# Gated grid convolution over 32 images: x in four whole slots, s in a ring of thirds, and a new order of work on all engines

**Profiler page.** One profiled execution on the slowest core, in us unless ns is written; L12 is line 12 of the kernel. 1 busy time (PEld: TensorE's weight loads), 2 busy tenths in 40 slices (PEclk: granted clock), 3 DMA queues, 4 the chain that ended last, 5 costly groups with the idle time before them and its releaser, 6 DMA issues.

```text
span 826.0 us, 7899 instructions
## 1 busy us (share of the span) xinstructions
PE 729.9 (88%) x1860; PEld 336.4 (41%) x1860; DVE 709.6 (86%) x832; ACT 665.0 (81%) x1031; POOL 388.0 (47%) x529
## 2 busy tenths in 40 slices
PE   1399999999999999999999999999999999999996
PEld 0244444444444444444444444444444444444442
DVE  5478999999899999989999998999999889999871
ACT  2788888889788888878888987888888788898763
POOL 3324554455454445455445545445545534545520
PEclk9999999999999999999999999999999999999998
DMA  9938999999899999989999998999999999999355
GB/s 359 430 161 334 401 391 402 390 389 382 351 400 405 392 381 386 384 365 407 384 392 381 388 383 364 407 387 389 382 387 402 392 367 382 388 378 392 154 229 229
DMA packets 28556, 302.82 MB, mean 367 GB/s; under 512 B 3296, under 2 KB 3936, under 8 KB 3936
## 3 DMA queue, kind: packets, MB, share of 16 engines
q1 hardware_dynamic: 28512, 302.33, 90.3%
HBM read 151.32 MB, written 150.99 MB: 366 GB/s over the span
## 4 chain that ended last, share of the span: by engine, by line
PE 78%; issue 9%; ACT 8%; DMA 3%; DVE 2%; SPq 0%; DVEq 0%; ACTq 0%
PE ps L669 52%; PE ps L672 20%; ACT junk L266 4%; DMA x_ring<-in_x 3%; ACT w_scaled L311 2%; PE ps_gate L644 2%; PE ps_gate L649 2%; PE ps_mean L633 1%; ACT hidden L301 1%; ACT expz L305 1%; DVE gate L560 1%; DVE scale L562 1%; DVE expz L558 1%; PE ps_gate L639 1%; PE ps_gate L621 0%
## 5 line engine op out<-in xcount | busy, mean ns | idle before, releaser
L669 PE MATMUL ps<-s_buf,w_scaled 128*128 128x512 f32 x1152 | 554.5, 610 | 0.0
L669 PEld LDWEIGHTS ps<-s_buf,w_scaled 128*128 128x128 f32 x1152 | 216.0, 194 | 238.7 <-issue 238.7
L266 ACT ACTIVATE junk<-x_ring,shift 128x1536 bf16<-128x1536 f32 x192 | 300.7, 1566 | 3.1
L332 ACT ACTIVATE x_ring<-ps,bias 128x1024 f32<-128x1024 f32 x192 | 212.4, 1106 | 61.5 <-PE ps L672 58.6
L508 DVE TENSOR_TENSOR s_buf<-s_buf,x_ring 128x1425 f32<-128x1425 f32 (+2 forms) x96 | 214.2, 2231 | 0.2 <-issue 0.2
L497 DVE SCALAR_TENSOR_TENSOR s_buf<-x_ring 128x2976 f32<-128x2976 f32 x64 | 213.5, 3336 | 0.3 <-DMA x_ring<-in_x 0.3
L672 PE MATMUL ps<-x_ring,w_plus_eye 128*128 128x512 f32 x384 | 196.1, 592 | 0.0
L451 POOL TENSOR_TENSOR s_buf<-s_buf,edge 128x64 f32<-128x64 f32 x32 | 101.7, 3178 | 156.7 <-DVE s_buf L508 156.7
L523 DVE SCALAR_TENSOR_TENSOR x_ring<-ps,bias,x_ring 128x1024 f32<-128x1024 f32 x96 | 123.1, 1282 | 24.7 <-PE ps L669 24.6
L672 PEld LDWEIGHTS ps<-x_ring,w_plus_eye 128*128 128x128 f32 x384 | 73.0, 190 | 91.8 <-issue 91.8
L516 DVE SCALAR_TENSOR_TENSOR s_buf<-x_ring 128x3072 f32<-128x3072 f32 x32 | 107.2, 3349 | 0.3 <-DMA x_ring<-in_x 0.3
(11 more groups left out here) (51 smaller groups left out, 355.3 us busy)
## 6 DMA issues: line engine op xcount, KB each, us to landing
x_ring<-in_x SPq DMA_DIRECT2D x96, 1536.0 KB, 11.0
out<-x_ring SPq DMA_DIRECT2D x96, 1536.0 KB, 6.1
fc<-in_fc SPq DMA_DIRECT2D x2, 64.0 KB, 11.0
mean_mix<-in_mean_mix SPq DMA_DIRECT2D x1, 64.0 KB, 12.1
gcn_w<-in_gcn_w SPq DMA_DIRECT2D x1, 64.0 KB, 11.7
eye<-in_eye SPq DMA_DIRECT2D x1, 64.0 KB, 11.4
gcn_b<-in_gcn_b SPq DMA_DIRECT2D x1, 0.5 KB, 12.0
```

Source lines behind the costliest of these rows:

```text
L266: nc.scalar.activation(junk[:, :], x_third(t, h // 2, h % 2 * HPIX, HPIX), ACT.Square, bias=of(shift, t), accum_out=stat(t, SQUARES + h)). ...
L332: nc.scalar.activation(x_chunk(t, q), ps_chunk(q), ACT.Identity, bias=of(bias, t)).then_inc(act_took, 1)
L669: last = nc.tensor.matmul(bank, w_scaled[t % 2][:, :], s_flat(t, pixel, BANK), start=kind != SEEDED, stop=kind != MIXED, skip_group_check= ...
```

**Timings so far.**

| | us |
|---|---|
| median of 3 runs | 826.65 (826.15 to 827.42) |
| profiled execution, its own time | 827.75 |
| its span | 826.0 |
| busy TensorE / VectorE / ScalarE / GpSimd | 729.9 / 709.6 / 665.0 / 388.0 |
| x third, issue to landing (median) | 11.0 |
| store of a third, issue to landing (median) | 6.1 |

**Task.**

```python
def reference(x, w_fc1, w_fc2, gcn_w, gcn_b):      # x: 32 images, 128 channels, 96 x 96 pixels, fp32
    v = group_norm(x, groups=32)                    # mean and variance of 4 channels x 9216 pixels
    y = sigmoid(relu(v.mean((2, 3)) @ w_fc1.T) @ w_fc2.T)    # one gate per image and channel
    xw = (v * y[:, :, None, None]) @ gcn_w          # over channels, at each pixel
    agg = sum over {pixel, its upper, its left neighbour} of norm * xw   # norm from the degrees
    return x + agg + gcn_b
```

**Modification.** x now stands in four slots of whole images, s in a ring of five thirds. The parameters are issued by ScalarE's queue and no longer behind x, mean_mix with a semaphore of its own; the first third arrives in two halves. The difference of two end pixels moves from ScalarE to GpSimd, the row copies at the ring's seam are gone, two row sums become one instruction in most images, and one small product with rstd is folded into others. The order of work changes on VectorE, ScalarE, TensorE and GpSimd. The last image runs its chunks in natural order, has VectorE add x instead of the mixed kind's extra products, and stores its last third in three parts.

```diff
-    RING = 11
+    SLOTS = 4
+    S_THIRDS = 5
+    def order(t):
+        return range(CHUNKS) if t == LAST else (0, 1, 6, 2, 3, 7, 4, 5, 8)
+    def kind(t, q):
+        return ADDED if t == LAST and q % KINDS == MIXED else q % KINDS
...
         def _(sp):
             def load(t, j):
-                n = t * THIRDS + j
-                if t:
-                    sp.wait_ge(x_in[j], 16 * t)
-                if n >= RING:
-                    before, third = divmod(n - RING, THIRDS)
-                    sp.wait_ge(out_stored[third], 16 * (before + 1))
+                if t >= SLOTS:
+                    sp.wait_ge(out_stored[j], 16 * (t - SLOTS + 1))
...
+            FIRST = TPIX // 2
+            sp.dma_start(x_third(0, 0, 0, FIRST), x_dram[0, :, 0:FIRST]).then_inc(first_rows_in, 16)
+            sp.dma_start(x_third(0, 0, FIRST, TPIX - FIRST), x_dram[0, :, FIRST:TPIX]).then_inc(x_in[0][0], 16)
...
-                store(t, 2)
+                store(t, 2, PER_THIRD if t == LAST else 1)
...
         def _(act):
+            act.dma_start(mean_mix[:, :], mean_mix_dram).then_inc(mean_mix_in, 16)
+            for dst, src in ((fc1, fc1_dram), (fc2, fc2_dram), (gcn_w, gcn_w_dram), (gcn_b, gcn_b_dram), (eye, eye_dram)):
+                act.dma_start(dst[:, :], src).then_inc(params_in, 16)
...
-                    copy_rows(t + 1)
-                    square(t + 1, 1)
-                take(t, 0)
-                seed(t, 3)
+                    take(t, 0)
+                    seed(t, 3)
                     square(t + 1, 2)
-                take(t, 2)
                     square(t + 1, 3)
-                take(t, 3)
-                seed(t, 6)
-                    take_ends(t + 1)
+                    take(t, 2)
+                    take(t, 3)
+                    seed(t, 6)
                     square(t + 1, 4)
-                take(t, 5)
                     square(t + 1, 5)
-                take(t, 6)
+                    take(t, 5)
                     take_moments(t + 1)
+                    if later:
+                        take_shift(t + 2)
+                    guess_rstd(t + 1)
+                    take(t, 6)
+                    take_hidden(t + 1)
                     seed(t + 1, 0)
-                    guess_rstd(t + 1)
-                    take_shift(t + 2)
-                    square(t + 2, 0)
-                    take_hidden(t + 1)
                     exp_gate(t + 1)
+                    if later:
+                        square(t + 2, 0)
                     scale_weights(t + 1)
-                take(t, 8)
+                    take(t, 8)
+                    if later:
+                        square(t + 2, 1)
                     take_bias(t + 1)
...
         def _(pool):
+            def ends(t):
...
                     fix_top(t + 1)
+                    fix_bottom_right(t + 1)
...
         def _(dve):
             def add_up(t, j):
                 if t >= 2:
-                    dve.wait_ge(chunk_mixed, (t - 2) * CHUNKS + (4, 8)[j])
+                    dve.wait_ge(chunk_mixed, (t - 2) * CHUNKS + (8, CHUNKS)[j])
...
             def add_up_and_left(t):
-                if t >= 2:
-                    dve.wait_ge(chunk_mixed, (t - 1) * CHUNKS)
+                if t:
+                    dve.wait_ge(chunk_mixed, (t - 1) * CHUNKS + 4)
...
+            for t in range(LAST):
+                add_up(t + 1, 0)
+                sum_rows(t + 1)
+                start_top(t + 1)
                 take(t, 1)
+                add_up(t + 1, 1)
+                add_up_and_left(t + 1)
                 take(t, 4)
-                    add_up_and_left(t + 1)
-                    sum_row(t + 1, H - 1)
-                    sum_row(t + 2, 0)
-                    start_top(t + 1)
-                    take_dev(t + 1)
-                    take_var(t + 1)
-                    end_top(t + 1)
-                    refine_rstd(t + 1)
+                take_var(t + 1)
+                take_dev(t + 1)
+                refine_rstd(t + 1)
+                end_top(t + 1)
                 take(t, 7)
+                scale_gate(t + 1)
+                add_left(t + 1, 1, 0, TROWS)
+            add_x_in_last()
...
         def _(pe):
-                if t + 1 < IMAGES:
-                    after[(7, 0)] = [lambda: mix_stats(t + 1)]
-                    if t + 2 < IMAGES:
-                        after[(7, 1)] = [lambda: mix_shift(t + 2)]
-                    after[(8, 1)] = [lambda: mix_hidden(t + 1), lambda: mix_gate(t + 1), lambda: mix_bias(t + 1)]
+                if t < LAST:
+                    after[6, 0] = lambda: mix_stats(t + 1)
+                    after[7, 1] = lambda: mix_hidden(t + 1)
+                    after[8, 0] = lambda: mix_gate(t + 1)
+                    after[8, 1] = lambda: mix_bias(t + 1)
+                if t + 2 < IMAGES:
+                    after[5, 1] = lambda: mix_shift(t + 2)
```

More of the change, by code:

```diff
@@ L47, in gated_grid_gcn @@
     SEEDED, ADDED, MIXED = range(KINDS)
-    ORDER = (0, 1, 6, 2, 3, 7, 4, 5, 8)
-    CHUNKS = len(ORDER)
+    CHUNKS = PIX // CPIX
+    PER_THIRD = CHUNKS // THIRDS
+    LAST = IMAGES - 1
     K_EDGE = float(np.sqrt(1.5) - 1.0)
     K_CORNER = float(np.sqrt(4.5) - 1.5)
-    ROW_0, T0, T1, T2, ROW_95, ENDS, SQUARES = range(7)
+    ROW_0, T0, T1, T2, ENDS, ROW_95, SQUARES = range(7)
     SUMS = SQUARES
@@ L56, in gated_grid_gcn, with taken @@
     STATS = EPS_COLUMN + 1
[L58 to L63, removed]
+    def order(t):
+        return range(CHUNKS) if t == LAST else (0, 1, 6, 2, 3, 7, 4, 5, 8)
+    def kind(t, q):
+        return ADDED if t == LAST and q % KINDS == MIXED else q % KINDS
+    def taken(t, q, by_dve):
+        return (t * (CHUNKS // KINDS) * (1 if by_dve else 2)
+                + sum((kind(t, p) == ADDED) == by_dve for p in range(q + 1)))
     ctx = ExitStack()
@@ L71, in sem @@
             return ctx.enter_context(nc.semaphore(name))
-        x_ring = sb("x_ring", [CH, W + RING * TPIX])
-        s_buf = [sb(f"s_buf{n}", [CH, PIX]) for n in range(2)]
+        x_slots = sb("x_slots", [CH, SLOTS * PIX])
+        s_ring = sb("s_ring", [CH, S_THIRDS * TPIX])
         junk = sb("junk", [CH, HPIX], bf16)
@@ L114, in gated_grid_gcn @@
         MIXED_SHIFT, MIXED_HIDDEN, MIXED_GATE, MIXED_BIAS = range(4)
+        mean_mix_in = sem("mean_mix_in")
         params_in = sem("params_in")
-        x_in = [sem(f"x_in{j}") for j in range(THIRDS)]
+        first_rows_in = sem("first_rows_in")
+        x_in = [[sem(f"x_in{n}_{j}") for j in range(THIRDS)] for n in range(SLOTS)]
         out_stored = [sem(f"out_stored{j}") for j in range(THIRDS)]
         eps_set = sem("eps_set")
-        row_0_summed = sem("row_0_summed")
+        rows_summed = sem("rows_summed")
         first_summed = sem("first_summed")
@@ L154, in gated_grid_gcn, with x_rows, wait_x, s_third @@
         dve_took = sem("dve_took")
-        N_PARAMS = 6 * 16
-        def place(t, j):
-            return (t * THIRDS + j) % RING
+        N_PARAMS = 5 * 16
         def x_third(t, j, first, n):
[L163 to L188, removed]
+            at = t % SLOTS * PIX + j * TPIX + first
+            return x_slots[:, at:at + n]
+        def x_rows(t, row, n):
+            return x_third(t, 0, row * W, n * W).rearrange("p (r w) -> p r w", w=W)
+        def wait_x(engine, t, j):
+            engine.wait_ge(x_in[t % SLOTS][j], 16 * (t // SLOTS + 1))
+        def s_third(t, j, first, n):
+            at = (t * THIRDS + j) % S_THIRDS * TPIX + first
+            return s_ring[:, at:at + n]
+        def s_rows(t, j, row, n):
+            return s_third(t, j, row * W, n * W).rearrange("p (r w) -> p r w", w=W)
         def ps_chunk(q):
@@ L193, in x_chunk, with wait_taken, place_before, third_at @@
         def x_chunk(t, q):
-            return x_third(t, ORDER[q] // THIRDS, ORDER[q] % THIRDS * CPIX, CPIX)
+            return x_third(t, 0, order(t)[q] * CPIX, CPIX)
+        def wait_taken(engine, t, q):
+            by_dve = kind(t, q) == ADDED
+            engine.wait_ge(dve_took if by_dve else act_took, taken(t, q, by_dve))
+        def place_before(t, q):
+            return (t, q - KINDS) if q >= KINDS else (t - 1, q - KINDS + CHUNKS)
+        def third_at(t, j):
+            return [q for q in range(CHUNKS) if order(t)[q] // PER_THIRD == j]
         def of(buf, t):
@@ L221, in _ @@
[L221 to L231, removed]
@@ L233, in _ @@
-            loads = ((n // THIRDS, n % THIRDS) for n in range(THIRDS, IMAGES * THIRDS))
+                if t >= SLOTS:
+                    sp.wait_ge(out_stored[j], 16 * (t - SLOTS + 1))
+                sp.dma_start(x_third(t, j, 0, TPIX),
+                             x_dram[t, :, j * TPIX:(j + 1) * TPIX]).then_inc(x_in[t % SLOTS][j], 16)
+            FIRST = TPIX // 2
+            sp.dma_start(x_third(0, 0, 0, FIRST), x_dram[0, :, 0:FIRST]).then_inc(first_rows_in, 16)
+            sp.dma_start(x_third(0, 0, FIRST, TPIX - FIRST), x_dram[0, :, FIRST:TPIX]).then_inc(x_in[0][0], 16)
@@ new lines, in store @@
```

(207 more changed lines are left out.)

93 lines of the change are left out of this document (39 added, 54 removed).

**After the run.** New time over old: 0.9152, so faster.

The changed kernel takes 756.58 us (755.72 to 757.67, 4 runs) against 826.65 us before: a ratio of 0.9152, 95% interval 0.9136 to 0.9168, 70 us less. The profiled execution has a span of 753.9 us, before 826.0. The two spans lie 72.1 us apart, the medians 70.

The account below looks back on a forecast made before the run. The prediction took a serial tail of 2.4 us between images, with no engine full, to set the period. From 826.65 it subtracted 35 (loop), 5 (clock), 10 (start) and 7 (end) for 770 us, range 752 to 792.

Parts of the forecast that it names:

- What bounded the kernel: Between images: a serial tail of hidden, gate and bias products through ScalarE and VectorE, no chunk between, 2.4 us, sets the period.
- 23.0 to 23.1 us an image: Loop over images: 1.15 us less an image, times 31 is 35 us; about 1.0 of the 2.4 us stays.
- The square ahead of the weight scaling: Between images on ScalarE: counted with the products themselves in the about 1.0 us of the 2.4 us that stays.
- half of the clock's cost: Images of 25.80 us at clock 0.93: six stretches cost about 10 us; a shorter gap spares half, 5 us.
- Start: Kernel start: with parameters early, squares follow the data and the first chunk starts near 27 instead of 36.58, 10 us.
- End: Last image: drops 12 products of 0.43 us, 5 us, and stores its last third in parts, 2 us.
- The way to the other side: Earlier statistics wait for VectorE's sums, holding TensorE 1.3 us every image beyond the gap's gain: about 850 us; slower 0.05.
- The DMA engines: Loop transfers: 409 GB/s needed at 23.05 us, about 406 available; a backlog builds, which four slots should carry.

**Why the prediction was right, and what it sized too small.**

The forecast was 770 us (752 to 792), faster; 756.58 us was measured. The main mechanism was right; the loop was under-sized by 18 us, and start and end were over-sized by 3.

- **What bounded the kernel: right, and the main cause of the gain.** Before, the hidden, gate and bias products of the next image followed each other through ScalarE and VectorE behind the last chunk, with no chunk between them for 2.4 us of every image; TensorE stood idle for 1.53 of these. The new orders on all engines put chunk work between the products, and only 0.31 us stays idle. With the order of work alone put back on all engines the changed kernel took 817.63 us: 61.0 of the 70 us are the orders. Its loop was then as long as that of the kernel before, 24.67 against 24.57 us an image.
- **Term missed: 23.0 to 23.1 us an image.** An image without a drop of the clock went from 24.20 to 22.70 us, 1.5 instead of 1.15 us less, 11 us over 31 images. The serial stretch itself gave back 1.2 us of idle time, close to the 1.15. The step that failed is a term put at nothing: before, TensorE also waited 0.38 us in every image ahead of the statistics product, for ScalarE's last square. The forecast had only the fear that this place would get worse; the wait went. With the old orders put back it returned at its 0.38 us. The sum had a gap of its own besides: with 1.0 of the 2.4 us staying it should have said 1.4 us less, and for saying 1.15 it gave no size.
- **The square ahead of the weight scaling was no loss.** The forecast counted ScalarE's square of the image after, which now stands ahead of the scaling of the weights, among what keeps the stretch open. But most of it stands where ScalarE would otherwise wait for VectorE's scale. With the square moved behind the scaling the kernel took 773.43 us, 16.9 more: ScalarE waited 0.81 us for the scale, its squares came late, and TensorE waited 0.68 us for them ahead of the statistics.
- **Term missed: half of the clock's cost.** Before, six images took about 1.6 to 1.7 us more at a mean granted clock of 0.93 (full speed is 2.4 GHz, the lower level 1.2). I gave back 5 of these 10 us; now the mean granted clock is 1.00 from the second image to the end, and all of them came back. With the 11 us above this is most of the 18. With the old orders put back the images of 25.80 us at 0.93 returned with the open stretch, so the two go together here. What the clock looks at was not tried.
- **Start: 10 us forecast, 8.3 found.** The first product ran at 6.31 instead of 16.80 us, as expected, and the statistics 8.8 us earlier. But the hidden product then waited until 24.23 for one semaphore that counts all parameters. The last of them, eye (the identity matrix), which that product does not read, took 20.3 us to land among the loads of x; the product's own input was there at 22.99. With the old start put back the kernel took 761.86 us, 5.3 more.
- **End: 7 us forecast, 5.9 found.** The last image drops twelve products of 0.43 us, and its last store of 512 KB lands in 4.4 instead of 6.1 us. Against this, TensorE waits 0.43 us ahead of its fourth chunk there: it starts at 737.66, just after GpSimd's last correction of that third of s (to 737.56). The end was not put back in a run of its own.
- **The way to the other side did not come.** I had feared TensorE waiting 1.3 us for VectorE's sums at the earlier statistics; after the first image the profile shows no such wait. The margin is small: in two of the last eight images (at 566.16 and 724.78) the chain that ended last runs through VectorE's sum, which was there some 0.1 us before the statistics product ran. That the orders hang together is shown otherwise: with TensorE's places alone put back the kernel took 865.45 us in its one run, more than the 826.65 of before, since ScalarE's seed and square then lie in the open stretch.
- **The DMA engines: right that they would not bind, wrong in their rate.** From 390 GB/s at a share of 0.96 I took 406 GB/s as full; 412 to 421 GB/s were moved at 1.00 to 1.01. With loads running one third of an image less far ahead the time was 756.43 us, the same, so that last third of room is not what carries the gain.

**What to carry to other kernels.**

Where a chain of small steps runs between large products, add up the large engine's waits ahead of every small product, the first of the chain too, and take that idle time as the gain, not the length of the stretch, which holds the small products themselves (here 1.91 us idle an image, of which 1.5 came back). Place enough large work between each two small products (here half a chunk), and order every engine for that place: half of such a change can be slower than none. A long instruction ahead of a step on the chain costs only what goes beyond the wait that it fills, so read what the engine would wait for there before charging its length. Issue the parameters in the order of their first use, and let each product wait for those alone that it reads: here one semaphore for all of them held a product about 1.2 us for a matrix that it does not read (an estimate from the trace; separate semaphores were not tried).

**What the runs showed of the hardware that was not expected.**

- The DMA engines held 412 to 421 GB/s, loads and stores together, over images of 22.70 us, from the third image until the loads ran out. The Trainium skill, "DMA: Bandwidth & Descriptors", section "Where 436 GB/s comes from", puts the fabric's ceiling at 435 GB/s and the limit from HBM for one core at about 358; this case's traces, of a kernel on one core, lie above the second and near the first, and here the measurement decides.
- A busy share near 1 did not tell how much more the DMA engines could move: 390 GB/s at a share of 0.96 before, 407 at 1.00 with the weights scaled ahead of the square, 412 to 421 at 1.00 to 1.01 in the changed kernel, and 428 at 1.01 in its first image. A third took some 4 us longer to land in the changed kernel than before, loads and stores alike, and after the start no engine waited for a load.
